# The tail of a DLRM tower kernel: layer 1 parts moved, idle products, shared loads and a split eviction

### Which function is being tuned?

```python
e = jnp.stack([tbl_0[ids[:, 0]], ..., tbl_26[ids[:, 26]]], axis=1)   # 2048 x 27 x 128
xactions = jnp.einsum('bfd,bgd->bfg', e, e)
z = xactions[:, _TRIL_I, _TRIL_J]                                    # 2048 x 351
h = jnp.concatenate([z, dense_ctx], axis=1)                          # 2048 x 367
h = jnp.maximum(h @ W_top1 + b_top1, 0.0)                            # 512 wide
h = jnp.maximum(h @ W_top2 + b_top2, 0.0)                            # 256 wide
y = h @ W_top3
```

### Which lines change?

In the last step, the first two quarters of layer 1 of block 6 are placed between the last two units of grams, and the other two behind them. Behind layer 3 of block 6, TensorE runs 24 products whose result nobody reads. The wrap of the last gram is stored from ScalarE's queue, while the gram itself stays on SyncE's. The twelve loads of the last z were four for each of SyncE, ScalarE and GpSimd; now they are six, three and three. The dense rows of the last z are loaded ahead of the last store. In the last layer 1, quarters 1 and 3 of hid are evicted from PSUM by VectorE, and ScalarE makes their high part.

```diff
--- before.py
+++ after.py
@@ -54,6 +54,7 @@
 SPAN = BLOCK // QUADS
 HSPAN = P // QUADS
 FILL = 16
+WARM = 24
 UNITS = BLOCK // (QUADS * FILL)
 RING = (F - 1) // 2
 WRAPPED = F + RING
@@ -184,6 +185,7 @@
         z_split = sem("z_split")
         sum1_done = sem("sum1_done")
         hid1_out = sem("hid1_out")
+        hid1_full = sem("hid1_full")
         hid1_high = sem("hid1_high")
         hid1_split = sem("hid1_split")
         sum2_done = sem("sum2_done")
@@ -255,14 +257,22 @@
         def weight_loads(i):
             return sum(1 + (j < ZCHUNKS and DROWS[j] > 0) for j in range(i % 2, i + 1, 2))
 
-        def load_pairs(eng, p, c, loaded):
-            for q in range(QUADS):
+        def store_wrap(eng, b):
+            rows = gram_dram[b % 2].rearrange("q a b s -> (q a) b s")
+            eng.dma_start(rows[:, F:WRAPPED], gram[:, 0:RING]).then_inc(wrap_stored, 16)
+
+        def load_pairs(eng, p, c, loaded, quads=range(QUADS)):
+            for q in quads:
                 a = c * AROWS
                 at = a if p else F - 1 - a
                 step = WRAPPED if p else -WRAPPED
                 pairs = bass.AP(gram_dram.tensor, (((p * QUADS + q) * 32 + at) * WRAPPED + a + 1) * SPAN,
                                 [[SPAN, RING], [(step + 1) * SPAN, AROWS], [1, SPAN]])
                 eng.dma_start(z[0:ZROWS, c, q * SPAN:(q + 1) * SPAN], pairs).then_inc(loaded, 16)
+
+        def last_full(n):
+
+            return z[:, 0] if n == N1 - 1 else hid[:, n % 2]
 
         block = ctx.enter_context(nc.Block())
 
@@ -323,7 +333,8 @@
                 sp.wait_ge(gram_copied, units_done(b, UNITS - 1))
                 rows = gram_dram[b % 2].rearrange("q a b s -> (q a) b s")
                 sp.dma_start(rows[:, 0:F], gram).then_inc(gram_stored, 16)
-                sp.dma_start(rows[:, F:WRAPPED], gram[:, 0:RING]).then_inc(wrap_stored, 16)
+                if b < LAST:
+                    store_wrap(sp, b)
 
             def wide_ahead(b, w):
                 sp.wait_ge(onehot_made, all_chunks(b - 1, w))
@@ -367,18 +378,21 @@
                 if b + 2 < BLOCKS:
                     for w in range(PBANKS):
                         wide_ahead(b + 2, w)
+                if b == LAST:
+                    sp.wait_ge(z_split, LAST * ZCHUNKS)
+                    for c in range(ZCHUNKS):
+                        if DROWS[c]:
+                            load_dense(LAST, c)
                 if b == 0 or b >= LAST - 1:
                     store_gram(b)
 
             for b in range(BLOCKS):
                 step(b)
 
-            sp.wait_ge(z_split, LAST * ZCHUNKS)
-            for c in range(ZCHUNKS):
-                if DROWS[c]:
-                    load_dense(LAST, c)
             sp.wait_ge(gram_stored, BLOCKS * 16)
             load_pairs(sp, LAST % 2, 0, z_in[0])
+            sp.wait_ge(wrap_stored, BLOCKS * 16)
+            load_pairs(sp, LAST % 2, 1, z_in[1], range(0, 2))
 
             sp.wait_ge(y_copied, BLOCKS + 1)
             sp.dma_start(out, y_sb[:].rearrange("p b h -> p (b h)")).then_inc(y_stored, 16)
@@ -424,7 +438,7 @@
             pool.wait_ge(z_split, LAST * ZCHUNKS)
             pool.wait_ge(gram_stored, BLOCKS * 16)
             pool.wait_ge(wrap_stored, BLOCKS * 16)
-            load_pairs(pool, LAST % 2, 2, z_in_last)
+            load_pairs(pool, LAST % 2, 2, z_in_last, range(3))
 
         @block.tensor
         def _(pe):
@@ -524,6 +538,12 @@
                         last = product2(p_mlp[m], m, n)
                         if n == N1 - 1:
                             last.then_inc(sum2_done, 1)
+
+            def stay_busy(products):
+
+                for _ in range(products):
+                    pe.matmul(p_turn[0][:, 0:BLOCK], w2_parts[:, 0, 0, 0:P], hid1_parts[:, 0, 0],
+                              start=True, stop=True)
 
             def layer3(b):
                 pe.wait_ge(hid2_out, (b + 1) * N2)
@@ -616,10 +636,12 @@
                 turn(LAST, 1, 2)
                 turn(LAST, 1, 3)
                 grams(LAST, 2)
+                layer1(LAST - 1, range(0, 2))
                 grams(LAST, 3)
-                layer1(LAST - 1, range(N1))
+                layer1(LAST - 1, range(2, N1))
                 layer2(LAST - 1, range(N1))
                 layer3(LAST - 1)
+                stay_busy(WARM)
 
             def last_layers():
                 for c in range(ZCHUNKS):
@@ -694,8 +716,8 @@
                     act.wait_ge(sum1_done, b * N1)
                 for c in range(ZCHUNKS):
                     if b == LAST and c == ZCHUNKS - 1:
-                        act.wait_ge(z_in[c], 16 * (BLOCKS * Z_LOADS[c] - QUADS))
-                        act.wait_ge(z_in_last, 16 * QUADS)
+                        act.wait_ge(z_in[c], 16 * (BLOCKS * Z_LOADS[c] - 3))
+                        act.wait_ge(z_in_last, 16 * 3)
                     else:
                         act.wait_ge(z_in[c], (b + 1) * (16 * Z_LOADS[c]))
                     act.activation(z_parts[0:ZK[c], 0, c], z[0:ZK[c], c], ACT.Copy).then_inc(z_high, 1)
@@ -711,6 +733,20 @@
                     .then_inc(hid1_out, 1)
                 act.wait_ge(hid1_out, b * N1 + (n + 1))
                 act.activation(hid1_parts[:, 0, n], hid[:, n % 2], ACT.Copy).then_inc(hid1_high, 1)
+
+            def last_layer1_out(n):
+                if n % 2:
+
+                    act.wait_ge(hid1_full, n // 2 + 1)
+                    act.activation(hid1_parts[:, 0, n], last_full(n), ACT.Copy).then_inc(hid1_high, 1)
+                    return
+                if n >= 2:
+                    act.wait_ge(hid1_split, LAST * N1 + (n - 1))
+                act.wait_ge(sum1_done, LAST * N1 + (n + 1))
+                act.activation(hid[:, 0], sum1_banks[n][:, 0:BLOCK], ACT.Relu, bias=b1_sb[:, n:n + 1])\
+                    .then_inc(hid1_out, 1)
+                act.wait_ge(hid1_out, LAST * N1 + n // 2 + 1)
+                act.activation(hid1_parts[:, 0, n], hid[:, 0], ACT.Copy).then_inc(hid1_high, 1)
 
             def layer2_out(b, m):
                 act.wait_ge(sum2_done, b * N2 + (m + 1))
@@ -807,20 +843,25 @@
                 copy_turned(LAST, 1, 2)
                 high_of_z(LAST - 1)
                 copy_gram(LAST, 2)
+                layer1_out(LAST - 1, 0)
+                layer1_out(LAST - 1, 1)
                 copy_gram(LAST, 3)
-                for n in range(N1):
-                    layer1_out(LAST - 1, n)
+                act.wait_ge(gram_copied, units_done(LAST, UNITS - 1))
+                store_wrap(act, LAST)
+                layer1_out(LAST - 1, 2)
+                layer1_out(LAST - 1, 3)
 
             def last_layers():
                 act.wait_ge(z_split, LAST * ZCHUNKS)
                 act.wait_ge(gram_stored, BLOCKS * 16)
                 act.wait_ge(wrap_stored, BLOCKS * 16)
-                load_pairs(act, LAST % 2, 1, z_in[1])
+                load_pairs(act, LAST % 2, 1, z_in[1], range(2, QUADS))
+                load_pairs(act, LAST % 2, 2, z_in[2], range(3, QUADS))
                 layer2_out(LAST - 1, 0)
                 layer2_out(LAST - 1, 1)
                 high_of_z(LAST)
                 for n in range(N1):
-                    layer1_out(LAST, n)
+                    last_layer1_out(n)
                 for m in range(N2):
                     layer2_out(LAST, m)
 
@@ -865,8 +906,14 @@
             def low_of_hid1(b, parts_of_h1):
                 for n in parts_of_h1:
                     dve.wait_ge(hid1_high, b * N1 + (n + 1))
-                    dve.tensor_tensor(hid1_parts[:, 1, n], hid[:, n % 2], hid1_parts[:, 0, n].bitcast(f32),
+                    full = last_full(n) if b == LAST else hid[:, n % 2]
+                    dve.tensor_tensor(hid1_parts[:, 1, n], full, hid1_parts[:, 0, n].bitcast(f32),
                                       ALU.subtract).then_inc(hid1_split, 1)
+
+            def full_of_hid1(n):
+                dve.wait_ge(sum1_done, LAST * N1 + (n + 1))
+                dve.tensor_scalar(last_full(n), sum1_banks[n][:, 0:BLOCK], b1_sb[:, n:n + 1], 0.0,
+                                  ALU.add, ALU.max).then_inc(hid1_full, 1)
 
             def copy_odd(h, g):
                 r = turns_done(LAST, h, g)
@@ -939,7 +986,10 @@
                 low_of_hid1(LAST - 1, range(N1))
                 copy_y(LAST - 1)
                 low_of_z(LAST)
-                low_of_hid1(LAST, range(N1))
+                full_of_hid1(1)
+                low_of_hid1(LAST, [0])
+                full_of_hid1(3)
+                low_of_hid1(LAST, range(1, N1))
                 copy_y(LAST)
 
             dve.memset(y_sb[:], 0.0).then_inc(y_copied, 1)
```

### What does the profiler show before the change?

How to read it: one execution, slowest core, us unless ns; L and a number is a source line. 1 busy time by engine, 2 the same in 40 slices (tenths; PEclk the granted TensorE clock), 3 DMA queues, 4 the chain that set the end, 5 groups by cost and what they waited for, 6 DMA issues and landing times.

```text
span 384.8 us, 14063 instructions
## 1 busy us (share of the span) xinstructions
PE 335.8 (87%) x6290; PEld 317.3 (82%) x6290; DVE 262.4 (68%) x471; ACT 152.3 (40%) x262; POOL 267.1 (69%) x274
## 2 busy tenths in 40 slices
PE   0678988579899999999999999989998999987786
PEld 0678877469798999899998998889897999876686
DVE  3789569349886887697878788678777788522111
ACT  2462353223345235443453344523453335434414
POOL 6888878777777777777777777777777777770110
PEclk9989999959999999999999999999999999999889
DMA  6995334453333534344422643344432532151310
GB/s 167 250 240 120 102 106 147 143 202 88 101 74 74 193 90 106 72 131 144 118 72 64 204 99 93 67 149 128 115 75 65 196 87 56 52 204 40 148 32 1
DMA packets 33925, 44.40 MB, mean 115 GB/s; under 512 B 19051, under 2 KB 25832, under 8 KB 33866
## 3 DMA queue, kind: packets, MB, share of 16 engines
q1 hardware_dynamic: 24314, 25.96, 23.7%
q0 software_dynamic: 8512, 17.31, 16.8%
q10 hardware_dynamic: 1040, 0.24, 0.3%
HBM read 32.99 MB, written 10.49 MB: 113 GB/s over the span
## 4 chain that ended last, share of the span: by engine, by line
PE 77%; ACT 6%; DVE 6%; issue 5%; DMA 5%; SPq 1%; ACTq 0%
PE p_pick L468 39%; PE p_gram L487 14%; PE p_mlp L493 8%; PE p_turn L444 5%; PE p_mlp L515 5%; DMA work<-in_tbl 4%; DVE onehot L845 3%; DVE parts L851 2%; ACT emb_t L664 2%; PE p_mlp L532 2%; ACT emb_t L670 1%; DMA work<-in_w_dense 1%; PE p_turn L515 1%; PE p_pick L493 1%; ACT work L718 1%
## 5 line engine op out<-in xcount | busy, mean ns | idle before, releaser
L401 POOL DMA_INDIRECT emb<-in_tbl,idx x262 | 263.8, 1007 | 80.6 <-issue 78.6
L845 DVE TENSOR_SCALAR onehot<-ids_wide,row_no 125x513 fp32r<-125x513 uint16 (+3 forms) x382 | 224.3, 645 | 63.4 <-PE p_pick L468 59.6
L468 PE MATMUL p_pick<-onehot,parts 125*128 125x256 f32 x1248 | 172.2, 292 | 22.1 <-DVE parts L851 16.6
L468 PEld LDWEIGHTS p_pick<-onehot,parts 125*128 125x128 f32 x1248 | 159.6, 196 | 25.4 <-issue 17.1
L664 ACT ACTIVATE emb_t<-p_pick 128x512 f32<-128x512 f32 (+1 forms) x46 | 39.8, 866 | 79.3 <-PE p_pick L468 78.9
L487 PE MATMUL p_gram<-emb_t 128*27 128x27 f32 x4096 | 57.8, 194 | 14.7 <-issue 5.7
L487 PEld LDWEIGHTS p_gram<-emb_t 128*27 128x27 f32 x4096 | 47.5, 105 | 26.8 <-issue 14.9
L670 ACT ACTIVATE emb_t<-p_turn 128x512 f32<-128x512 f32 x60 | 43.5, 728 | 19.7 <-PE p_turn L444 16.8
L689 ACT ACTIVATE work<-p_gram 128x432 f32<-128x432 f32 x32 | 17.0, 531 | 65.1 <-PE p_gram L487 60.8
L444 PE MATMUL p_turn<-ident,emb 128*128 128x128 f32 x256 | 38.9, 277 | 0.9 <-DMA emb<-in_tbl,idx 0.9
L493 PE MATMUL p_mlp<-z_parts,w_parts 117*128 117x256 f32 (+2 forms) x252 | 36.0, 289 | 1.1 <-issue 1.1
(11 more groups left out here) (39 smaller groups left out, 95.2 us busy)
## 6 DMA issues: line engine op xcount, KB each, us to landing
gram_dram<-work SPq DMA_DIRECT2D x8, 864.0 KB, 3.7
work<-in_tbl SPq DMA_DIRECT2D x9, 480.0 KB
emb<-in_tbl,idx POOLq DMA_INDIRECT x262, 3.3
ids_wide<-in_ids_p SPq DMA_DIRECT2D x30, 129.0 KB, 4.0
gram_dram<-work SPq DMA_DIRECT2D x8, 416.0 KB, 4.7
work<-gram_dram SPq DMA_DIRECT2D x84, 29.2 KB
ids_wide<-in_ids_p SPq DMA_DIRECT2D x9, 128.2 KB, 7.6
emb<-in_tbl SPq DMA_DIRECT2D x2, 480.0 KB
```

Of the source, the lines that this page charges most:

```text
L401: pool.indirect_dma_start(emb[:, h, slot], None, tables[f], bass.IndirectOffsetOnAxis(idx[:, b, h, at:at + 1], 0),).then_inc(landed, 16)
L468: last = pe.matmul(p_pick[w % 2][:, cols], rows, onehot[:, hot, cols], start=c == 0 and part == 0 and n == tables_of(w)[0], stop=c == CHUN ...
L845: dve.tensor_scalar(onehot[:, made % ONEHOTS, 0:runs * run], ids, row_no[0:ROWS, number:number + 1], None, ALU.is_equal)\
```

### How long did it take before?

| | before |
|---|---|
| median of 3 runs (all) | 384.56 us (384.56, 386.67, 384.37) |
| time of the profiled execution | 386.65 us |
| its span | 384.8 us |
| its mean granted TensorE clock | 0.973 |
| TensorE matmul busy | 335.8 us (87%) |
| VectorE, ScalarE, GpSimd busy | 262.4, 152.3, 267.1 us |
| chain that ended last, share of TensorE | 77% |

### What happened to the run time?

Change in run time: +1.0%.

| | before | after |
|---|---|---|
| median (runs) | 385.49 us (4: 384.37 to 386.67) | 390.38 us (4: 388.45 to 390.94) |
| ratio, 95% interval | | 1.0101 [1.0066, 1.0135] |
| time of the profiled execution | 386.65 us | 390.52 us |
| its span, mean granted clock | 384.8 us, 0.973 | 388.7 us, 0.967 |
| gram store issued to gram landed | 3.5 us | 5.6 us |

What follows compares the result with a forecast made beforehand. It took TensorE and what it waits for to set the end. A start of the last layers 1.1 us later, less 1.7 from the clock and 0.4 from splitting hid, gave -1.0 us; predicted 383.2 us, range 381.0 to 385.2.

Steps and rivals of the forecast that it cites:

- The step that failed: Layer 3 of block 6, followed along TensorE: ends about 1.3 us earlier, near 369.3 us.
- The term for the start of the last layers: Behind the 24 idle products: the last layers start near 372.3 us, 1.1 us later than in the kernel before.
- The idle products: Behind layer 3 of block 6: the 24 products take 2.9 to 3.2 us, and the clock is up in return.
- The instruction hole: Last unit of grams: seven layer 1 products hide about 1 of 2.26 us; eleven delay the gram store 1.5 to 2 us.
- The shared loads and stores: Last z: should be there near 372.3 us, with three second-engine loads left and the wrap store no longer queued behind the other.
- The terms that held: Last layers: 36 products take 4.3 us instead of 6.1, giving 1.7; hid split over two engines gives 0.3 to 0.5.
- The way to the other side: Hole stays whole, added products at half clock, gram stored 3.5 us later, z landing after the idle products: 386.0 us.

### Why was the prediction wrong?

The stages below are counted in single traces from ScalarE's first eviction (copy of a finished sum out of PSUM) of layer 2 of block 5, which opens the last step. The tail is the time from there to the last copy of y. "Old" layers are those of block 6, the last layers those of block 7, whose input is z.

**The main cause.** ScalarE runs its instructions in order, and in `last_layers` its wait for the gram stores and its loads of z stand ahead of its eviction of the old layer 2. In the kernel before, the loads were issued by 368.30 us and the first half of layer 2 was ready at 368.64, so this cost nothing. The change stores gram later (19.5 us into the tail instead of 17.2) and has the first half of layer 2 ready earlier (25.5 instead of 27.0). The eviction was held 2.4 us, TensorE idled 2.9 us, its granted clock fell to 0.50, layer 3 took 1.87 us instead of 1.05 and the 24 idle products 5.2 us instead of the 3.0 that they take at full clock. With the two evictions alone moved ahead of the loads, 3.9 of the 4.3 us that the change had added to the tail went away, and the ratio to the kernel before fell from 1.0101 [1.0066, 1.0135] to 1.0027 [0.9979, 1.0074]. The Trainium skill, "TensorE: Matmul & The Clock Gate", in the table ahead of its first section, gives ScalarE's queue as strict FIFO; the trace agrees, with the finished sums of layer 2 left standing for 2.4 us behind three loads of 0.8 us each.

**What sets it off.** The two quarters of layer 1 ahead of the last unit of grams. With this move alone the eviction was held 3.0 us, the tail took 2.75 us more, and the kernel 1.0112 times as long, a ratio that can't be told from that of the whole change.

**The step that failed.** The prediction let layer 3 end 1.3 us earlier, near 369.3, by following TensorE alone; it ended at 371.85. Counted from the opening of the last step it started 0.9 us later than before, not earlier. The term for the start of the last layers was +1.1 us and measured +6.3 (35.9 against 29.5). The prediction saw that gram would be stored later, and asked only whether z would be there in time, never what else waits behind the stores in ScalarE's queue.

**The idle products.** Priced at 2.9 to 3.2 us. That is right at full clock (2.99 us with them alone added to the kernel before, where the tail grew by 0.4 us), but in the changed kernel they ran at half clock and took 5.2. They were meant to keep the clock up and came after the pause behind which it fell. They ended at 377.1, 2.8 us after z was whole. Still they are not the main cost: in the changed kernel without them the last layers ran at half clock, and only 1.2 of their 5.2 us came back.

**The instruction hole.** TensorE stood still for 2.26 us in the last unit of grams, waiting for nothing that the profile shows. The prediction had about 1 us of this hidden by the layer 1 products in its place, and gram stored 1.5 to 2 us later. The hole shrank to 1.49 us, ten products of layer 1 behind it ran at a granted clock of 0.50 to 0.68 and took 2.13 us, and a second hole of 0.26 us came in front of the last 11 products of grams; gram was stored 2.3 us later. In the five other kernels with this move the ten took 1.45 to 1.47 us, but the second hole was 1.09 to 1.38 us, and gram was stored 2.4 to 3.1 us later. The direction was right and the delay too small: the second hole had no term in the sum.

**The shared loads and stores.** The prediction took it as a gain that the wrap (the first 13 columns of gram, stored again) no longer queues behind gram. It was a loss: gram took 5.6 us to land instead of 3.5 before, and 4.7 when the wrap went back to one queue. So 0.9 us of the 2.1 belong to the side-by-side stores; the rest is there with the layer 1 move alone (4.6). The wrap landed no sooner: 5.75 us after the first store's issue, against 5.6 with both in one queue and the layer 1 move alone, and 5.1 in the kernel before. The Trainium skill, "DMA: Bandwidth & Descriptors", § Issuing engines are not separate DMA queues, says that DMAs of all issuing engines share the same 16 DMA engines and interleave, so that only issue time is saved. By that rule the side-by-side stores gain no more than the 0.4 us of one issue and hold back the one that is needed first; the traces agree. On the time of the whole kernel this is small: with the evictions moved ahead, putting the wrap back in one queue shortened the tail by 0.6 us in one trace, and the ratios (1.0027 and 1.0017) don't resolve it.

**The terms that held.** From the start of the last layer 1 to the last copy of y it took 9.6 us instead of 11.6, a gain of 2.0 against the 2.1 forecast: 11 products per us instead of 7, and 0.3 us from hid on two engines, which is what this stretch is shorter than with the idle products alone (9.85). The sum was then -1.0 us forecast and +4.3 measured in the tail.

**The way to the other side.** It was named as the added products at half clock, gram stored 3.5 us later and z landing after the idle products, at 386.0 us. The ten products did run at half clock, but z landed before the idle products ended; the kernel got slower by another path. With the evictions moved ahead, z does come last: TensorE then waits 0.9 us for it.

### What carries over to other kernels?

When a change delays a store and speeds up the compute beside it, list what stands behind the store's wait in each engine's program order, not only who reads the data. A wait and a batch of DMA issues ahead of an eviction cost nothing until the eviction becomes ready first; put the eviction ahead of them. Put idle products in place of a pause, not behind it: behind a pause of 2.9 us these ran at half clock and took 5.2 us instead of 3.0.

### What did the runs show of the hardware?

- The holes in which TensorE waits for nothing that the profile shows lie at a fixed distance in instructions. In the changed kernel there are 10 + 117 = 127 products between the holes of 1.49 and 0.26 us, 254 instructions with their weight loads; in the kernel before, by its timeline, 121 + 7 = 128 between holes of 2.26 and 0.17 us. The Trainium skill, "Runtime: NRT & Kernel Launch", § Instruction fetch mechanics, states that instructions are refilled in blocks of 256; the spacing agrees. That late instructions make the holes is argued from this spacing, and no run here isolates it.
- Wider products in the place of the hole shortened it, from 2.26 us to between 0.95 and 1.5, and opened a second. In the changed kernel the work between the two took 3.67 us at half clock and the second hole 0.26 us; with the layer 1 move alone the work took 2.56 us and the hole 1.37. The sum, from the end of one hole to the end of the next, was 3.93 and 3.94 us, and 3.66 to 3.94 in the four other kernels with this move, so here the faster work only made the hole longer.
- Gram landed 3.5 us after its issue in both kernels with layer 1 behind the last unit, and 4.6 to 4.7 us in all three with layer 1 ahead of it and both stores in one queue. There the wrap's issue took 1.8 to 1.9 us instead of 0.42. Why is left open.
- In the changed kernel TensorE idled 2.9 us and its granted clock was 0.50 when products came again. Behind pauses of 2.9 and 2.8 us in two other kernels (without the idle products, and with the wrap put back) it was still 1.00 for about 2 us and then fell to 0.50. With the eviction moved ahead, the pauses beside layer 3 were under 0.7 us and the clock stayed at 1.00 through the idle products; the kernel before has pauses as short there but no idle products, and its clock fell behind layer 3.
